# The differences of the staged up and down weights to their means, made on GpSimd instead of VectorE

**Profile.** The page is one execution under the profiler, slowest core; times in us unless marked ns, Lnnn a source line. Parts: engine busy times, 40 slices in busy tenths (PEclk is TensorE's granted clock), DMA queues, the critical chain, the costliest instruction groups (busy, mean ns, idle before and its releaser), DMA issues.

```text
span 239.6 us, 2917 instructions
## 1 busy us (share of the span) xinstructions
PE 235.9 (98%) x1084; PEld 197.5 (82%) x1084; DVE 176.8 (74%) x213; ACT 135.5 (57%) x189; POOL 1.2 (0%) x5
## 2 busy tenths in 40 slices
PE   8999999999999999999999999999999999999995
PEld 8998888888887888888888888888888888888884
DVE  4988989996989679799999994887863452523054
ACT  5499989797999789985475541631513131322000
POOL 1000000000000000000000000000000000000000
PEclk9999999999999999999999999999999999999999
DMA  6999902485389945734622202110220760000045
GB/s 187 409 410 408 375 12 42 168 304 189 92 308 307 347 156 191 229 101 200 210 71 75 89 10 80 20 68 0 88 90 0 196 242 0 3 0 0 0 164 186
DMA packets 12509, 36.09 MB, mean 151 GB/s; under 512 B 1360, under 2 KB 2384, under 8 KB 12496
## 3 DMA queue, kind: packets, MB, share of 16 engines
q1 hardware_dynamic: 12352, 35.92, 42.8%
q10 hardware_dynamic: 144, 0.00, 0.0%
HBM read 33.82 MB, written 2.10 MB: 150 GB/s over the span
## 4 chain that ended last, share of the span: by engine, by line
PE 98%; DVE 1%; issue 0%; DVEq 0%
PE psum L473 15%; PE psum L475 15%; PE psum L477 15%; PE psum L569 10%; PE psum L568 10%; PE psum L570 10%; PE psum L368 3%; PE psum L362 3%; PE psum L433 2%; PE psum L410 2%; PE psum L434 2%; PE psum L411 2%; PE psum L396 2%; PE psum L395 2%; PE psum L455 2%; PE psum L454 2%
## 5 line engine op out<-in xcount | busy, mean ns | idle before, releaser
L569 PE MATMUL psum<-w_low,y_high 128*128 128x512 f32 (+1 forms) x114 | 43.9, 385 | 0.0
L570 PE MATMUL psum<-w_high,y_low 128*128 128x512 f32 (+1 forms) x114 | 43.9, 385 | 0.0
L568 PE MATMUL psum<-w_high,y_high 128*128 128x512 f32 (+1 forms) x114 | 43.9, 385 | 0.0
L1065 DVE TENSOR_TENSOR y_low<-hidden,y_high 128x1024 fp32r<-128x1024 f32 x14 | 17.0, 1223 | 25.5 <-ACT y_high L771 25.3
L771 ACT CAST y_high<-hidden 128x1024 fp32r<-128x1024 f32 x14 | 14.7, 1054 | 35.0 <-PE psum L570 35.0
L473 PE MATMUL psum<-y_high,w_high 128*128 128x512 f32 x88 | 34.4, 391 | 0.0
L475 PE MATMUL psum<-y_low,w_high 128*128 128x512 f32 x88 | 34.3, 390 | 0.0
L477 PE MATMUL psum<-y_high,w_low 128*128 128x512 f32 x88 | 34.2, 389 | 0.0
L473 PE MATMUL psum<-y_high,plain_w_high 128*128 128x512 f32 x66 | 25.8, 391 | 0.0
L475 PE MATMUL psum<-y_low,plain_w_high 128*128 128x512 f32 x66 | 25.7, 389 | 0.0
L477 PE MATMUL psum<-y_high,plain_w_low 128*128 128x512 f32 x66 | 25.7, 389 | 0.0
(11 more groups left out here) (108 smaller groups left out, 406.5 us busy)
## 6 DMA issues: line engine op xcount, KB each, us to landing
ring<-in_m SPq DMA_DIRECT2D x34, 512.0 KB, 4.6
ring<-in_w SPq DMA_DIRECT2D x9, 512.0 KB, 3.8
hidden<-in_w SPq DMA_DIRECT2D x6, 512.0 KB, 12.4
scratch<-in_w SPq DMA_DIRECT2D x5, 512.0 KB, 4.3
hidden<-in_x SPq DMA_DIRECT2D x4, 512.0 KB, 5.8
scratch<-in_x SPq DMA_DIRECT2D x1, 2048.0 KB, 10.1
out<-scratch SPq DMA_DIRECT2D x7, 256.0 KB, 2.0
hidden<-in_cond_w SPq DMA_DIRECT2D x2, 128.0 KB, 2.2
```

The source lines that it names most:

```text
L568: nc.tensor.matmul(dst, h_high, w_high[:, w_set, m], start=start, stop=False, skip_group_check=part)
L569: nc.tensor.matmul(dst, h_high, w_low[:, w_set, m], start=False, stop=False, skip_group_check=part)
L570: return nc.tensor.matmul(dst, h_low, w_high[:, w_set, m], start=False, stop=stop, skip_group_check=part)
L1065: nc.vector.tensor_tensor(h_part(y_low, u), hidden_of(u).rearrange("p (h t) -> p h t", h=2), h_part(y_high, u).bitcast(F32), ALU.subtract)\
```

**Timings so far.**

| what | value |
|---|---|
| time, median of 3 runs | 241.85 us (241.63 to 242.14) |
| the profiled execution | 241.41 us, span 239.6 us |
| TensorE busy | 235.9 us, 98% |
| VectorE busy | 176.8 us, 74%, 213 instructions |
| ScalarE busy | 135.5 us, 57% |
| GpSimd busy | 1.2 us, 5 instructions |
| TensorE's share of the chain that ended last | 98% |
| mean granted clock of TensorE | 0.999 |

**Task.**

```python
W = weights[condition]
hidden = einsum('bct,bcd->bdt', x, W)            # conditioned mix of x, 1024 tokens x 512

def binary_diff_weight(w, base):
    d = w - base
    coeff = mean(abs(d))                          # one number for the whole matrix
    return base + coeff * sign(d)

W1, W2, W3 = (binary_diff_weight(w, m) for ...)   # gate and up 1792 x 512, down 512 x 1792
gate = einsum('bsh,ih->bsi', hidden, W1)
up   = einsum('bsh,ih->bsi', hidden, W3)
out  = x + einsum('bsi,hi->bsh', silu(gate) * up, W2)
```

**Patch.** The subtraction keeps its operands, its waits and its semaphore, and becomes an instruction of GpSimd. GpSimd's list has the zeroing of `mix_diag` and then the 14 subtractions in order. VectorE's list has none of them; the order of the rest of it is as before. ScalarE's, SyncE's and TensorE's lists are unchanged.

```diff
         @block.gpsimd
         def _(pool):
+            def absorb(r):
+
+                pool.wait_ge(staged_w[r % 3], 16 * (r // 3 + 1))
+                pool.wait_ge(staged_m[r % 2], 16 * (r // 2 + 1))
+                nc.gpsimd.tensor_tensor(stage_w[r % 3], stage_w[r % 3], stage_m[r % 2], ALU.subtract)\
+                  .then_inc(diff_ready, 1)
+
             nc.gpsimd.memset(mix_diag, 0.0).then_inc(diag_zeroed, 1)
+            for r in range(2 * PAIRS):
+                absorb(r)
...
-            def absorb(r):
-                dve.wait_ge(staged_w[r % 3], 16 * (r // 3 + 1))
-                dve.wait_ge(staged_m[r % 2], 16 * (r // 2 + 1))
-                nc.vector.tensor_tensor(stage_w[r % 3], stage_w[r % 3], stage_m[r % 2], ALU.subtract)\
-                  .then_inc(diff_ready, 1)
-
...
             full(2)
-            absorb(0)
             early_gate(1)
...
             sums_low(3)
-            absorb(1)
             full(4)
...
             t_low(2, T3)
-            absorb(2)
             t_add(3)
             sums_low(4)
-            absorb(3)
-
-            first, second = ABSORBED
+
             for q in SEVEN[1:]:
                 boundary = q in (PAIRS - 1, 2 * PAIRS - 1)
                 c12(q - 1)
                 if not boundary:
                     full(q + 1)
-                if q in first:
-                    absorb(first[q])
...
-                if q in second:
-                    absorb(second[q])
                 if q - 1 >= PAIRS:
                     times_straight(q - 1)
```

**Predicted.** TensorE was taken to set the time, so 17.1 us off VectorE brings zero gain, plus a few tenths for single waits: 242.2 us predicted, range 241.6 to 245.0 us.

**Outcome.** Slower: a run takes 3.1% more time than it did.

The changed kernel takes 249.58 us (median of 4 runs, 247.22 to 250.52), the kernel before 241.74 us beside it: a ratio of 1.031 with a 95% interval of 1.0275 to 1.0345. It is slower by some 7.8 us. The profiled execution took 249.94 us, with a span of 248.0 us and a granted clock of 1.00.

The account below looks back on a forecast made before the run.

Parts of the forecast that it names:

- TensorE sets the time and there is nothing to gain: From 100 to 120 us TensorE is busy for all 20.00 us, so a faster VectorE list gives back almost nothing.
- GpSimd's subtraction takes about 2.2 us, by an estimate: Each subtraction moved to GpSimd: estimated 2.2 us, from the skill page's 4497 ns for a float32 tensor_tensor twice as wide.
- A late difference is affordable: Tightest place: last staged part there at 67.9 us, ScalarE takes the sign at 71.84 us, leaving 3.9 us.
- If GpSimd delays VectorE by less than the 1.14 us that it frees, nothing is lost: In VectorE's fullest step, 108.89 to 118.41 us: delays under the 1.14 us freed per step cost nothing.
- strongest way to a slower kernel: VectorE stands still while GpSimd runs, losing 1.2 to 1.9 us net per step; chance of any slower result 0.38.
- the slack read in TensorE's step from 109 to 118 us is used up after two of some four full steps: With VectorE standing still, its net loss uses up the step's 1.7 us of slack after two of some four full steps.
- the bad case: VectorE stands still for as long as GpSimd runs, and the kernel ends near 245 us.
- TensorE's product behind VectorE's second addition from PSUM has 1.7 us of slack: Addition ends at 114.03 us, product starts at about 115.7 us: 1.7 us of slack, 2.8 us without the subtraction.

**Why the prediction was wrong.**

The main cause of the outcome: while a 128x1024 subtraction runs on GpSimd, VectorE does not advance with an instruction whose two input tensors lie in SBUF (the memory that holds the weights and the other operands; TensorE's results are in PSUM). Thirteen of VectorE's instructions were held up by 25.2 us in all, where the change had taken 17.1 us off it. TensorE, which had never waited past its start, stood still for 6.0 us by the profile and for an estimated 8.8 us by its matmuls between 30 and 140 us (449 instead of 488, at 0.225 us each), and the kernel went from 241.74 to 249.58 us. With VectorE's own work left as it was and 14 such subtractions of constants run on GpSimd for nobody, it took 253.32 us against 241.97.

Point by point:

- *TensorE sets the time and there is nothing to gain.* Right. With only 16 of the 1024 columns subtracted on GpSimd, VectorE's list was 14 wide instructions shorter and the time was 241.58 us against 241.97, no measurable gain.
- *GpSimd's subtraction takes about 2.2 us, by an estimate.* Nearly. It takes 2.38 to 2.41 us undisturbed and 2.6 to 2.7 us on average, as it waits for VectorE too. The Trainium skill, page "GPSIMD Engine Reference", section "Performance versus the Vector engine", has 4497 ns for twice the width, half of which is a little below the trace's 2.40 us.
- *A late difference is affordable.* Right. A narrow subtraction handed over 3.2 us after its start, behind five fills of a buffer, left the time at 241.61 us against 241.97.
- *If GpSimd delays VectorE by less than the 1.14 us that it frees, nothing is lost.* The condition does not hold; this is the step that failed. Each stall is up to 2.2 us and 1.9 us on average (25.2 us over 13), so VectorE's busy time grows by 0.7 us net per subtraction (9.7 us over 14). The prediction named this standstill as its strongest way to a slower kernel and took it for the less likely case. It also priced it too high there, at 1.2 to 1.9 us net, with two to two and a half times VectorE's 1.22 us, though its own estimate of 2.2 us gives 1.1.
- *If VectorE does stand still, the slack read in TensorE's step from 109 to 118 us is used up after two of some four full steps.* Wrong for the kernel as a whole, and it made the bad case too small, at 245 us. That stretch has VectorE's highest busy share, 19.65 of 20.00 us, but the changed kernel lost no TensorE time between 100 and 120 us. It lost 2.1 us between 30 and 50, 1.9 between 65 and 80 and 1.4 between 80 and 100. Around the step that was read, the slack was about as read: a stall of 2.2 us at 111.79 us cost TensorE nothing, and after the next one at 119.31 us it waited 0.6 us. Ahead of it the stalls come closer together, three of 2.2 us each between 54.8 and 66.2 us, and TensorE waited 1.3 us at the end of them. There work also goes back and forth between VectorE and ScalarE, and ScalarE was busy for all of 65 to 80 us in the kernel before; how much each of the two adds was not tested. The earliest case is the first subtraction: it began at 31.84 us, between the coefficient and the first weights made with it, and a 128x512 instruction of VectorE took 2.89 us instead of 0.75. TensorE waited 0.6 us behind it, and 1.5 us behind the second. With the first subtraction alone back on VectorE the kernel took 246.12 us.
- *TensorE's product behind VectorE's second addition from PSUM has 1.7 us of slack.* That was worked out for one wait, and most of the loss came at others: of the 6.0 us that TensorE waited, 1.6 were for this addition and 3.8 for the low parts of weights that VectorE had to make. The net loss does not stay in one step: 9.7 us more of VectorE's busy time cost 7.8 us of kernel time here, 18.3 us more cost 11.4 with the needless subtractions, and 6.7 us more cost 4.2 with the first one back. In each of the three, between six and eight tenths of what VectorE lost net arrived at the end.

The Trainium skill, page "SBUF — State Buffer", section "Who interferes with whom", states this: a VectorE instruction with two SBUF inputs contends with a GpSimd instruction that reads SBUF, "not with one that only writes it", and one with at most one SBUF input, outside VectorE's 2-port performance modes, does not. The section "SBUF: two separate sides" calls it an exclusive lock for the whole instruction. This case's traces agree on each point: the stalls end with GpSimd's instruction; with fills of 128x512 zeros on GpSimd, 36.9 us of them in place of the wide subtractions, VectorE's forms kept their undisturbed means; and an instruction with one input in PSUM took its usual 0.69 us from 89.28 us on, in the middle of a subtraction of GpSimd that ran from 88.54 to 90.93 us. Put into the sum, the standstill makes VectorE's net loss the sum of the stalls less 17.1 us, here 8.1 us (9.7 by busy time). How much of it reaches the end depends on the slack all along the way, and not on that of one step.

**What to carry to other kernels.**

In this case, moving a two-input subtraction from VectorE to GpSimd freed VectorE only where VectorE was idle or on work that does not read two SBUF operands. So price such a move, before it is made, as GpSimd's duration less VectorE's, charged to VectorE: here at most 2.4 less 1.2 us each, and 0.7 us on average, a loss either way. Here GpSimd's fills, which only write, cost nothing, and VectorE's work on PSUM ran free beside a subtraction; those are the pairings to look for.

The stretch in which an engine is busiest need not be the one in which a delay costs most: at 19.65 of 20.00 us VectorE still had room for one stall. Look also at where several delays fall close together, at where two engines hand work back and forth ahead of the bottleneck, and at single instructions between a global value and the first work that needs it.

**What the runs showed of the hardware.**

The order of arrival decides who waits. In the changed kernel GpSimd's subtraction takes 2.38 to 2.41 us when VectorE is idle, on PSUM or within 0.03 us of an instruction's end, and 2.56 to 3.28 us when it finds an instruction of VectorE with two SBUF inputs under way, the more the longer that one has left.

These lines of the kernel after, GpSimd first and then VectorE, stand for the exception:

```profile
88.54 2.39 POOL L360 TENSOR_TENSOR ring<-ring 128x1024 f32<-128x1024 f32 x1 [1.78 <-DMA ring<-in_m]
```

```profile
89.28 0.69 DVE L1042 TENSOR_TENSOR hidden<-psum,scratch 128x512 f32<-128x512 f32 x1 [0.84 <-PE psum L486]
...
90.08 1.93 DVE L995 SCALAR_TENSOR_TENSOR ring<-sign,coeff,ring 128x1024 f32<-128x1024 fp8e4 x1
```

Both of VectorE's start while GpSimd subtracts (88.54 to 90.93 us). The first has one input in PSUM and runs free. The second has two tensors in SBUF, one of them in fp8, and is stretched by 0.65 us until GpSimd is done.

Also unexpected was the spread: 247.22 to 250.52 us over four runs of the changed kernel, and 244.05 to 247.56 with the first subtraction back, against 241.22 to 242.14 us before. GpSimd starts when its data land, so where it meets VectorE may differ from run to run; that this is the reason was not tested.
